# A four-layer graph network in one kernel: the order of gathers and scatters on GpSimd

### What does this kernel compute?

```python
edge_index = jnp.stack([src, dst])
edge_index_t = jnp.stack([src, dst], axis=1)
h = jnp.maximum(_layernorm(x, axis=-1), 0.0)
x = x + _L0_gnn_ref(h, L0_gnn_W, L0_gnn_a, edge_index_t)
...
# inside a layer (layer 0, graph attention):
h = input @ W.T
score = (h @ a1)[src] + (h @ a2)[dst]
alpha = jnp.clip(jnp.exp(-jax.nn.leaky_relu(score, SLOPE)), -5.0, 5.0)
rowsum = jax.ops.segment_sum(alpha, src, num_segments=num_nodes)
h_prime = jax.ops.segment_sum(alpha[:, None] * h[dst], src, num_segments=num_nodes)
h_prime = h_prime / rowsum[:, None]
```

### Which lines change?

GpSimd's loop now issues, for each tile j, the gathers of tile j of group c and then the scatter of tile j of group c - 4. The wait for free row buffers comes before tile 0's gathers, the three waits of the scatters come after tile 0's gathers and before the first scatter. The first four groups are gathered in whole, and the last four scattered in whole. Nothing else changes.

```diff
-    def gather(i, b):
+    def gather(i, b, j):
+        for (of, _), rows, index in zip(s.gathers, s.rows, s.index):
+            pool.indirect_dma_start(rows[:, b, j, :], None, of[:, :],
+                                    bass.IndirectOffsetOnAxis(ap=index[:, b, j:j + 1], axis=0)
+                                    ).then_inc(s.gathered[b], 16)
+
+    def ready_to_gather(i, b):
         pool.wait_ge(s.staged, RING * i + b + 1)
         if beyond(i, b, RING):
             for rows_read in used:
                 pool.wait_ge(rows_read, RING * (i - 1) + b + 1)
-        settle()
+
+    def scatter(i, b, j):
+        grp = RING * i + b
+        if j == 0:
+            if beyond(i, b, 1):
+                pool.wait_ge(s.scattered, grp * (16 * J))
+            else:
+                all_zeroed(pool, g_, layer)
+            pool.wait_ge(s.to_ready, grp + 1)
+            pool.wait_ge(s.total_ready, grp + 1)
+            settle()
+        pool.indirect_dma_start(table[:, :], bass.IndirectOffsetOnAxis(ap=s.to[:, b, j:j + 1], axis=0),
+                                s.total[:, b, j, :], None, compute_op=ALU.add).then_inc(s.scattered, 16)
+
+    def first_gathers(i, b):
+
+        if not beyond(i, b, RING):
+            ready_to_gather(i, b)
+            settle()
+            for j in range(J):
+                gather(i, b, j)
+
+    def both(i, b):
+
+        ahead = not (isinstance(i, int) and RING * (i + 1) + b >= EDGE_GROUPS)
+        if ahead:
+            ready_to_gather(i + 1, b)
+            settle()
         for j in range(J):
-            for (of, _), rows, index in zip(s.gathers, s.rows, s.index):
...
-    pipeline(pool, EDGE_GROUPS, [(0, gather), (4, scatter)])
+            if ahead:
+                gather(i + 1, b, j)
+            scatter(i, b, j)
+
+    pipeline(pool, EDGE_GROUPS, [(0, first_gathers), (4, both)])
     pool.wait_ge(s.scattered, 16 * J * EDGE_GROUPS)
```

More of the change, by code:

```diff
@@ L597, in gather @@
                 pool.wait_ge(rows_read, RING * (i - 1) + b + 1)
-        settle()
-        for j in range(J):
-            for (of, _), rows, index in zip(s.gathers, s.rows, s.index):
[L601 to L617, removed]
-    pipeline(pool, EDGE_GROUPS, [(0, gather), (4, scatter)])
+    def scatter(i, b, j):
[21 more added lines that the diff above has]
+            settle()
+        for j in range(J):
+            if ahead:
+                gather(i + 1, b, j)
+            scatter(i, b, j)
+    pipeline(pool, EDGE_GROUPS, [(0, first_gathers), (4, both)])
     pool.wait_ge(s.scattered, 16 * J * EDGE_GROUPS)
```

### What did one profiled run look like?

The page is one execution under the profiler, slowest core; times in us unless marked ns, Lnnn a source line. Parts: engine busy times, 40 slices in busy tenths (PEclk is TensorE's granted clock), DMA queues, the critical chain, the costliest instruction groups (busy, mean ns, idle before and its releaser), DMA issues. The chain is left out here.

```text
span 5048.3 us, 79585 instructions
## 1 busy us (share of the span) xinstructions
PE 3445.5 (68%) x17768; PEld 2715.5 (54%) x17768; DVE 3143.9 (62%) x14454; ACT 2231.7 (44%) x4711; POOL 3056.9 (61%) x2770
## 2 busy tenths in 40 slices
PE   0334443356666598897999999799976665665777
PEld 0333333345555355554666666599965554554666
DVE  0666666567776577874544444488865555555998
ACT  0232222234333466664444444366643333333666
POOL 0677777778887100004777777444457777775555
PEclk9866666656555789998999999899986666667999
DMA  6344444446666545543666666566633333333555
GB/s 230 87 91 93 90 90 92 89 113 148 147 144 146 185 152 167 175 141 80 119 119 120 120 119 122 129 208 208 210 120 45 45 45 46 45 45 84 187 188 172
DMA packets 420142, 625.75 MB, mean 124 GB/s; under 512 B 67184, under 2 KB 221702, under 8 KB 418671
## 3 DMA queue, kind: packets, MB, share of 16 engines
q1 hardware_dynamic: 254588, 466.57, 27.2%
q0 software_dynamic: 156800, 154.58, 21.8%
q10 hardware_dynamic: 8562, 2.74, 0.3%
HBM read 339.02 MB, written 284.62 MB: 124 GB/s over the span
## 5 line engine op out<-in xcount | busy, mean ns | idle before, releaser
L616 POOL DMA_INDIRECT sums<-edges_total,edges_scatter_to x784 | 1239.2, 1581 | 290.4 <-issue 230.4
L601 POOL DMA_INDIRECT edges_rows<-x,edges_index x784 | 754.7, 963 | 920.7 <-DVE edges_index L630 683.0
L146 DVE BATCH_NORM_STATS2 edges_stats<-edges_rows 128x6 f32<-128x128 f32 x1176 | 267.0, 281 | 873.2 <-DMA edges_rows<-x,edges_index 642.7
L778 PE MATMUL edges_p_tail<-edges_msg,edges_equal 128*128 128x256 f32 (+1 forms) x1960 | 447.8, 403 | 292.1 <-DVE edges_equal L760 223.9
L778 PEld LDWEIGHTS edges_p_tail<-edges_msg,edges_equal 128*128 128x128 f32 x1960 | 392.4, 257 | 397.2 <-DVE edges_equal L760 283.5
L196 ACT ACTIVATE edges_rows<-edges_rows,edges_shift,edges_rstd 128x128 f32<-128x128 f32 x1176 | 468.1, 480 | 232.8 <-DVE edges_shift L182 201.5
L601 POOL DMA_INDIRECT edges_rows<-in_x,edges_index x392 | 375.2, 957 | 249.2 <-DVE edges_index L630 130.3
L778 PE MATMUL edges_p_tot<-edges_msg,edges_equal 128*128 128x129 f32 (+1 forms) x1960 | 416.6, 404 | 9.9 <-DVE edges_equal L760 6.3
L2155 ACT ACTIVATE nodes_h<-nodes_slots,nodes_shift,nodes_rstd 128x128 f32<-128x128 f32 x784 | 323.0, 482 | 222.6 <-DVE nodes_shift L2030 222.6
L778 PEld LDWEIGHTS edges_p_tot<-edges_msg,edges_equal 128*128 128x128 f32 x1960 | 403.5, 316 | 21.1 <-issue 17.3
L904 PE MATMUL edges_p_turned<-ident,edges_rows 128*128 128x128 f32 x196 | 54.1, 431 | 457.2 <-ACT edges_rows L196 457.2
(11 more groups left out here) (257 smaller groups left out, 8759.7 us busy)
## 6 DMA issues: line engine op xcount, KB each, us to landing
sums<-zeros SPq DMA_DIRECT2D x192, 264.0 KB
x<-nodes_done SPq DMA_DIRECT2D x196, 256.0 KB, 2.6
nodes_slots<-x SPq DMA_DIRECT2D x196, 256.0 KB, 2.7
nodes_slots<-sums SPq DMA_DIRECT2D x98, 512.0 KB, 3.6
sums<-zeros SPq DMA_DIRECT2D x9, 2838.0 KB, 28.8
sums<-zeros SPq DMA_DIRECT2D x192, 133.0 KB
sums<-zeros SPq DMA_DIRECT2D x192, 132.0 KB
nodes_t<-sums SPq DMA_DIRECT2D x98, 258.0 KB, 2.8
```

Source lines behind the costliest of these rows:

```text
L146: ins = dve.bn_stats(stats[:, k, :], x)
L601: pool.indirect_dma_start(rows[:, b, j, :], None, of[:, :], bass.IndirectOffsetOnAxis(ap=index[:, b, j:j + 1], axis=0)).then_inc(s.gathere ...
L616: pool.indirect_dma_start(table[:, :], bass.IndirectOffsetOnAxis(ap=s.to[:, b, j:j + 1], axis=0), s.total[:, b, j, :], None, compute_op=AL ...
L778: ins = pe.matmul(to(j), pairs(s.equal[:, b % 2, :], k)[:, j * P:(j + 1) * P], messages(k), start=(k == j), stop=(k == J - 1))
```

### How long did it take before?

| | |
|---|---|
| median of 3 runs | 5034.13 us (5028.09 to 5050.26) |
| the profiled execution, its own time | 5049.98 us |
| its span in the profile | 5048.3 us |
| GpSimd (POOL) busy | 3056.9 us, 61% |
| TensorE (PE) busy | 3445.5 us, 68% |
| VectorE (DVE) busy | 3143.9 us, 62% |
| ScalarE (ACT) busy | 2231.7 us, 44% |
| scatters (L616) | 784 of 1581 ns, 1239.2 us |
| gathers (L601), in all three forms | 1372, 1324.9 us |

### Did it help?

Run time went up by 2.9%.

The changed kernel takes 5187.5 us in the median of 4 runs (5182.59 to 5196.28), the kernel before, over the runs beside it, 5041.1 us. The ratio is 1.0294 (95% interval 1.0263 to 1.0326): 2.9% slower. The profiled span went from 5048.3 to 5180.9 us.

A forecast was written before the change was run, and what follows sets the result against it. GpSimd's time for one group of 512 edges was taken to bound the edge stages. 5034 + 85 for switching + 50 and 25 for landing gave about 5190 us; likeliest 5170, 8 times in 10 between 5055 and 5240.

The forecast's parts named there:

- The landing term: Waiting for the previous group's scatters: 50 us in stage 1, 25 us in stage 2; two gathers per tile just cover it.
- Sums seen as ready early: Gathers 1 to 3 now stand behind the wait for this group's sums, ready over half a period early: counted nothing.
- The price of switching: In all four edge stages, gathers after scatters and scatters after gathers take longer in every tile: about 85 us.
- The way to the other side: Edge stages: free switching, hidden landing, earlier VectorE tails give 5020 us; chances: over 0.5% faster 0.05, within 0.5% 0.13.

### Why was the prediction right, and where its terms were off?

**Outcome.** 5170 us was forecast (5055 to 5240) and a sum of 5190 written out; measured were 5187.5 us. The sum put the growth at 160 us, and it was 146. Direction, size and the main mechanism were right, but that the sum came so close is in part luck: it had 49 us too many for switching and 35 us too few for waiting. The likeliest value was put below the sum because regular switches might cost less, which they did.

**What bounds the kernel.** The prediction read that GpSimd's time per group sets the pace of the edge stages. That held: the four edge stages grew by 146 us when GpSimd's busy time grew by 36 us and its idle time by 110 us, while no other engine's busy time in them grew by more than 22 us.

**Main cause.** GpSimd now waits with too little work in front of the wait. A group's first scatter must wait until all scatters of the group before have landed and until its sums are ready; before the change the gathers of four tiles lay between, now those of one. Idle time before the scatters grew by 110.7 us (290.4 to 401.1), three quarters of the loss. Of the 110.5 us of idle time that the edge stages gained, 82 lie between groups, where the sums were ready at least 2.5 us before, so that it was the landing that GpSimd waited for. Putting a second tile's gathers ahead of the wait, with gathers and scatters still alternating (six switches a group instead of eight), took the loss from 2.94% to 1.04%. In edge stage 1, moving the waits alone, with gathers and scatters in two blocks as before, gave the whole loss of the stage: 689.9 us, against 690.2 with the change and 637.1 before. With the wait for the landing alone moved, that stage still took 682.8 us.

**The landing term: right in stages 1 and 2, missing in 0 and 3.** It was forecast at 1.1 us a group with one gather between, 50 us in stage 1, and about 25 us in stage 2. The waits between groups grew by 47 us in stage 1 and by 18 in stage 2 (with late sums, idle time grew by 52 and 30). For stage 2 the forecast took the 3.96 us of one group in the drain (the last four groups of a stage, which have no gathers left to issue); the first group drained there had waited 3.00 us, and behind one tile's gathers most groups lost only 0.3 us over the bare issue. In stages 0 and 3 two gathers were said to just cover the landing; the waits between groups grew by 10 and 7 us, and idle time by 14 in each. With the waits early but gathers and scatters in two blocks, these two stages grew by only 4.4 and 3.4 us, late sums included, so the cover does suffice as long as scatters follow each other. With alternation it is just short. Having the last two scatters of a group follow each other brought the waits between groups in stages 0, 2 and 3 from 35 to 10 us; what makes the rest was not separated. The Trainium skill, "DMA: Bandwidth & Descriptors", section "Anatomy of one DMA", puts the fixed cost of a DMA that GpSimd issues, setup and completion, at about 2.0 us, most of it the receipt of the last write. The trace agrees in size: in the drain of stage 0 a scatter is waited for 2.69 us after GpSimd has ended its instruction, the 0.30 us of issue included.

**Sums seen as ready early: wrong.** The prediction judged the wait for the sums from the steady state and counted nothing. At the start of a stage nothing has run ahead yet: the first scatter of stage 1 waited 7.17 us instead of 3.46, and in stages 0, 2 and 3 it waited 4.1, 6.9 and 3.8 us instead of 0.3. Moving all three waits behind the first tile's gathers, with gathers and scatters in two blocks, took 5118.0 us; with the sums' waits put back behind all gathers and only the landing wait left early it took 5098.8. This term is about 20 us. In the steady state the prediction was right: there the sums stood ready 2.5 us or more before they were needed.

**The price of switching: over twice too high for this kernel.** It was forecast at 85 us, by giving each tile the prices that the first gathers and the first scatter had after a switch: 1.01, 0.98 and 1.63 us. GpSimd's busy time grew by 36 us. When the order repeats in each tile, the gathers take 0.98 and 0.95 us and the scatters 1.62, and in stage 1 0.98 and 1.59, so a group costs 0.25 us more instead of 0.5, and in stage 1 next to nothing instead of 0.4. The 49 us too many here stand against the late sums and the waits in stages 0 and 3 that weren't counted.

**The way to the other side.** The rival forecast of 5020 us wanted free switches, a landing hidden behind one tile's gathers and shorter ends of the stages. None of the three came: switches cost 36 us, the landing 82, and the waits of the last four groups of each stage grew by 11 us in all.

**Why the wait can't simply go.** Scatters of two groups may add to the same row. The same page of the Trainium skill says, in the section "Two DMAs through the same engine are not ordered", that only the completion semaphore tells that a DMA's data has landed, even on the same queue. No run here left the wait out. What can be chosen is how much work stands between the last scatter and this wait.

### What carries over to other kernels?

Where an engine issues DMAs in order and one of them must wait for earlier ones to land, count the work between the last of those and the wait, and hold it against the landing time that the profile shows where nothing lies between (in the drain of a stage). Interleaving two streams finely spends that cover even though no instruction is added, and the engine's busy share barely shows it. Look at the first and last groups of a loop by themselves: a wait that costs nothing in the steady state can be bare there.

### What did the runs show that was not expected?

The duration of a GpSimd indirect DMA depends on what went before it. In blocks, gathers take 1.02, 0.98 and then 0.94 us, scatters 1.62, 1.58 and then 1.56 us; strictly alternating, gathers take 0.98 and 0.95 us and scatters 1.62 us, so switches that come in each tile cost less than two long blocks suggest. Second, in edge stage 1 some gathers and scatters are much longer than others. In the trace with two tiles' gathers ahead of the waits, the second gather after the last scatter takes 1.51 us here, where the first takes 1.02 us; VectorE's line is from the same trace:

```profile
1402.31 1.57 POOL L616 DMA_INDIRECT sums<-edges_total,edges_scatter_to  x1 [0.30 <-issue]
1404.19 1.02 POOL L595 DMA_INDIRECT edges_rows<-sums,edges_index  x1 [0.30 <-issue]
1405.51 1.51 POOL L595 DMA_INDIRECT edges_rows<-sums,edges_index  x1 [0.30 <-issue]
1406.19 0.69 DVE L1092 TENSOR_TENSOR edges_x_rows<-edges_x_rows,edges_exp_arg 128x512 f32<-128x512 f32 x1
```

In stage 0 of that kernel no position of the gathers averages above 1.02 us. The long ones of stage 1 have one thing in common: in this stage of the six profiled kernels 127 gathers and scatters took over 0.2 us more than 0.98 or 1.59 us, and all 127 ran while VectorE ran this TENSOR_TENSOR, once in each group. Of the 1993 that didn't overlap it none was so long; another 232 overlapped it without harm. Whether this instruction or one right beside it holds GpSimd up was not tested. In the kernel with two tiles' gathers ahead the longer instructions give back about 18 us of what covering the wait wins in that stage (GpSimd busy 523.56 against 505.45 us before).
